# Last expert in two banks, spikes' squares and roots reordered, no variance in the output test, operands at other addresses

**Profiler page.** The page is one execution under the profiler, slowest core; times in us unless marked ns, Lnnn a source line. Parts: engine busy times, 40 slices in busy tenths (PEclk is TensorE's granted clock), DMA queues, the critical chain, the costliest instruction groups (busy, mean ns, idle before and its releaser), DMA issues.

```text
span 193.8 us, 4360 instructions; the slowest of 8 cores (191.8 to 193.8 us)
## 1 busy us (share of the span) xinstructions
PE 188.2 (97%) x1542; PEld 177.0 (91%) x1542; DVE 147.8 (76%) x460; ACT 95.5 (49%) x265; POOL 77.8 (40%) x94
## 2 busy tenths in 40 slices
PE   7999999999999999999999999999999989999993
PEld 5889998999898999999999999999988777999992
DVE  1288777899698778958979867989878966677853
ACT  3166454640550334552467747657475421676550
POOL 5110496001031056948655854146541611253620
PEclk9999999999999999999999999999999999998999
DMA  5999634000000005342000000000000000000000
GB/s 114 197 323 320 218 110 108 5 0 0 3 2 3 0 7 159 109 110 59 0 0 3 0 0 3 2 2 3 0 0 3 0 0 5 0 0 5 0 0 27
DMA packets 5383, 9.20 MB, mean 47 GB/s; under 512 B 754, under 2 KB 2162, under 8 KB 5362
## 3 DMA queue, kind: packets, MB, share of 16 engines
q1 hardware_dynamic: 5074, 8.83, 16.1%
q10 hardware_dynamic: 288, 0.10, 0.2%
HBM read 8.80 MB, written 0.13 MB: 46 GB/s over the span
## 4 chain that ended last, share of the span: by engine, by line
PE 94%; DVE 2%; issue 1%; POOL 1%; ACT 0%; DVEq 0%; POOLq 0%
PE bank L413 89%; PE bank L1335 3%; PE bank L561 1%; PE bank L628 0%; DVE x_own L1368 0%; POOL rstd L462 0%; ACT gw L1079 0%; DVE x_own L1350 0%; PE bank L556 0%; PE bank L753 0%; PE bank L550 0%; DVE fired L1089 0%; DVE stats L503 0%; PE bank L771 0%; DVE x_own L1109 0%
## 5 line engine op out<-in xcount | busy, mean ns | idle before, releaser
L413 PE MATMUL bank<-xT_hi,w_hi 128*128 128x256 f32 x162 | 48.9, 302 | 0.0
L1267 ACT ACTIVATE hid<-bank,cols 128x256 f32<-128x256 f32 x96 | 38.8, 477 | 18.3 <-PE bank L413 18.2
L413 PE MATMUL bank<-xT_lo,w_hi 128*128 128x256 f32 x162 | 45.3, 280 | 0.0
L413 PE MATMUL bank<-xT_hi,w_lo 128*128 128x256 f32 x162 | 45.3, 280 | 0.0
L1286 POOL TENSOR_TENSOR h_lo<-hid,h_hi 128x512 fp32r<-128x512 f32 x21 | 30.8, 1466 | 35.4 <-DVE h_hi L1276 35.4
L413 PEld LDWEIGHTS bank<-xT_hi,w_hi 128*128 128x128 f32 x162 | 30.7, 190 | 0.2 <-issue 0.2
L413 PEld LDWEIGHTS bank<-xT_hi,w_lo 128*128 128x128 f32 x162 | 30.8, 190 | 0.0
L413 PEld LDWEIGHTS bank<-xT_lo,w_hi 128*128 128x128 f32 x162 | 30.7, 190 | 0.0
L413 PE MATMUL bank<-idle_rows 128*128 128x256 bf16 x209 | 29.2, 292 | 1.2 <-POOL idle_rows L1587 1.1
L1161 ACT ACTIVATE s_buf<-bank 128x256 f32<-128x256 f32 x44 | 16.9, 384 | 25.5 <-PE bank L413 25.3
L1276 DVE CAST h_hi<-hid 128x512 fp32r<-128x512 f32 x44 | 23.3, 539 | 7.2 <-ACT hid L1267 3.8
(11 more groups left out here) (184 smaller groups left out, 332.3 us busy)
## 6 DMA issues: line engine op xcount, KB each, us to landing
raw<-in_w SPq DMA_DIRECT2D x16, 256.0 KB, 2.9
rows<-in_rows SPq DMA_DIRECT2D x1, 836.5 KB, 11.3
gw<-in_w SPq DMA_DIRECT2D x1, 512.0 KB, 8.4
w_down<-in_w SPq DMA_DIRECT2D x1, 448.0 KB, 9.9
gw<-in_w SPq DMA_DIRECT2D x1, 384.0 KB, 7.9
gw<-in_wt SPq DMA_DIRECT2D x1, 320.0 KB, 9.9
x<-in_x SPq DMA_DIRECT2D x2, 128.0 KB, 3.0
gw<-in_w SPq DMA_DIRECT2D x2, 128.0 KB, 4.7
```

What stands on the lines that cost most here:

```text
L413: return nc.tensor.matmul(dst, lhsT, rhs, start=start, stop=stop)
L1267: nc.scalar.activation(half_of(hid[:, G % HIDS, :], k), half_of(UP[G % 2], k), ACT.Silu, bias=cols[:, t:t + 1]).then_inc(m_silu, 1)
```

**Starting point.**

- time, median of 3 runs: 194.51 us (194.34 to 194.52)
- the profiled execution's own time: 195.55 us
- its span on the slowest core (core 7): 193.8 us (the cores: 191.8 to 193.8 us)
- TensorE matmul busy: 188.2 us, 97%
- VectorE, ScalarE, GpSimd busy: 147.8 us (76%), 95.5 us (49%), 77.8 us (40%)
- share of TensorE in the chain that ended last: 94%
- filler matmuls (`idle_rows`): 209, busy 29.2 us

**Computes.**

```python
x = x + 0.5 * _L0_ffn_ref(_layernorm(x), ...)
x = x + _L0_attn_ref(_layernorm(x), ...)
x = x + 0.5 * _L0_ffn_ref(_layernorm(x), ...)
x = x + 0.5 * _L1_ffn_ref(_layernorm(x), ...)      # calls 0 and 1 of the second feed-forward
x = x + _L1_attn_ref(_layernorm(x), ...)           # spikes
x = x + 0.5 * _L1_ffn_ref(_layernorm(x), ...)      # call 2

# _L1_attn_ref
Q = (layer_norm(query @ Wq.T + bq, gq, betaq) >= 1.0)   # K and V alike: spikes
...
out = einsum(attn * scale, V) >= 0.5
out = layer_norm(out @ Wo.T + bo, go, betao) >= 1.0     # the output test

# _L1_ffn_ref, 8 experts, top 2 of them weighted by comb
h = silu(einsum('td,edh->eth', flat_x, w1) + b1)
y = einsum('eth,ehd->etd', h, w2) + b2
flat_out = einsum('etd,te->td', y, comb)
```

**Change tried.** The last expert's second 128 tokens go to another bank (`UP[0]`), and its final down products are ordered by token tile, with a semaphore (`m_rows`) for the first; its bias additions move ahead. For the spikes, VectorE squares Q of tile 0 where it squared Q of tile 1, ScalarE's squares are divided 2 and 3 where they were 3 and 2, and the roots of chunk 0 stand together ahead of norm 9. The output test has no variance step: ScalarE squares x + sqrt(eps), and 1/P goes into the level, which is prepared earlier. Two groups of filler matmuls go. The pads change so that all tiles behind them stand at other addresses.

```diff
-FIRE_STEPS = [("bias 0", 1), ("bias 1", 1), ("square 1", 1), ("scaled 0", 1), ("scaled 1", 1), ("spikes 0", 3), ("spikes 1", 3)]
-SQUARES_S = [(1, 2, 0), (2, 1)]
+FIRE_STEPS = [("bias 0", 1), ("square 0", 1), ("bias 1", 1), ("scaled 0", 1), ("scaled 1", 1), ("spikes 0", 3), ("spikes 1", 3)]
+SQUARES_S = [(1, 2), (2, 1, 0)]
...
-LOOK_V = ends([("heads", 1), ("fire", 1), ("squares", 1), ("variance", 1), ("spikes", T), ("add", 1)])
+LOOK_V = ends([("heads", 1), ("fire", 1), ("squares", 1), ("spikes", T), ("add", 1)])
...
-        ["stats", "moments"], ["bias 0", "bias 1", "square 1", "scaled 0", "scaled 1"],
-        ["fire", "squares", "variance", "spikes", "add"], ["stats", "moments", "norm"], [""] * IDLE_EARLY, [""] * IDLE_FREE]
+        ["stats", "moments"], ["bias 0", "square 0", "bias 1", "scaled 0"],
+        ["fire", "squares", "spikes", "add"], ["stats", "moments", "norm"], [""] * IDLE_EARLY, [""] * IDLE_FREE]
...
+AHEAD_OF_LAST1 = {1: LAST - 2, 2: LAST - 1}
...
 TENSOR_ORDER
-    down1.1:13 up1.1:15 sum1.1:6 down1.1:14-15 norm.9:0 fire.1:0-1 look.0:0 idle.1:0-1 idle.2:0-4 look.0:1-9 idle.3:0-4
+    down1.1:13 up1.1:15 sum1.1:6 down1.1:14-15 norm.9:0 fire.1:0-1 look.0:0 idle.1:0-1 idle.2:0-3 look.0:1-9 idle.3:0-3
 SCALAR_ORDER
-    up1.1:13-14 sum1.1:5-6 up1.1:15 fire.0:0-1 norm.9:0 fire.1:0-1 look.0:0-3 norm.10:0 up1.2:0-6 route.6:0 sum1.2:0
-    up1.2:7-8 sum1.2:1 up1.2:9-10 sum1.2:2 up1.2:11-12 sum1.2:3-4 up1.2:13 sum1.2:5 up1.2:14 sum1.2:6 up1.2:15""")
+    up1.1:13-14 sum1.1:5 fire.0:0 sum1.1:6 up1.1:15 fire.0:1 norm.9:0 fire.1:0-1 look.0:0-3 norm.10:0 up1.2:0-6 route.6:0 sum1.2:0
+    up1.2:7-8 sum1.2:1 up1.2:9-10 sum1.2:2 up1.2:11-12 sum1.2:3-4 up1.2:13 sum1.2:5 up1.2:14-15 sum1.2:6""")
 VECTOR_ORDER
-    down1.1:18-20 sum1.1:4 fire.0:0-1 sum1.1:5 fire.0:2-4 sum1.1:6 last1.1:1 sum1.1:7 norm.9:0-1 fire.0:5 fire.1:0-1
-    fire.0:6 fire.1:2-6 look.0:0-1 own.0:1 rows.0:3 look.0:2-5 norm.10:0-3 down1.2:0-2 route.6:0-3 down1.2:3 down1.2:5
+    down1.1:18-20 sum1.1:4 last1.1:1 fire.0:0-2 sum1.1:5 fire.0:3-4 sum1.1:6 fire.0:5 sum1.1:7 norm.9:0-1 fire.0:6
+    fire.1:0-6 look.0:0-1 own.0:1 rows.0:3 look.0:2-4 norm.10:0-3 down1.2:0-2 route.6:0-3 down1.2:3 down1.2:5
...
-    down1.2:13 sum1.2:1 down1.2:15-17 last1.2:0 sum1.2:2 down1.2:18-20 sum1.2:3-6 last1.2:1 sum1.2:7""")
+    down1.2:13 sum1.2:1 down1.2:15-17 last1.2:0 sum1.2:2 down1.2:18-20 sum1.2:3-5 last1.2:1 sum1.2:6-7""")
 GPSIMD_ORDER
-    out.0:6 norm.7:0 down1.0:0-3 split1.0:30-31 down1.0:4-6 down1.1:0-4 norm.8:0 down1.1:5-6 fire.0:0 norm.9:0 fire.0:1
+    out.0:6 norm.7:0 down1.0:0-3 split1.0:30-31 down1.0:4-6 down1.1:0-4 norm.8:0 down1.1:5-6 fire.0:0-1 norm.9:0
...
-        var = sb("var", [P, HALVES, 3 * T])
+        root_eps = sb("root_eps", [P, 1])
...
-        sb("to_line_of_x", [P, 72])
+        sb("to_line_of_x", [P, 16])
...
-            if t == 1:
-                pool.wait_ge(fires[c]["vector"], FIRE_V["square 1"])
+            pool.wait_ge(fires[c]["vector"], FIRE_V["square 0"])
...
-                nc.scalar.activation(squares[0][:, cut(t)], out_sum[:, cut(t)], ACT.Square,
+                nc.scalar.activation(squares[0][:, cut(t)], out_sum[:, cut(t)], ACT.Square, bias=root_eps[:, :],
...
             elif k == 3:
-                dve.wait_ge(look["scalar"], T + 1 + T)
-                nc.vector.tensor_scalar(var[:, 0, 0:T], square_sum[:, 0, 0:T], 1.0 / P, EPS, ALU.mult, ALU.add).then_inc(v, 1)
-            elif k == 4:
-                dve.wait_ge(v, LOOK_V["variance"])
+                dve.wait_ge(v, LOOK_V["squares"])
                 dve.wait_ge(rows_done, len(ROWS_V))
                 for t in range(T):
+                    dve.wait_ge(look["scalar"], T + 1 + t + 1)
                     nc.vector.scalar_tensor_tensor(
-                        out=so[:, t, :], in0=rows[:, R_BETA + 3 * P:R_BETA + 4 * P], scalar=var[:, 0, t:t + 1],
+                        out=so[:, t, :], in0=rows[:, R_BETA + 3 * P:R_BETA + 4 * P], scalar=square_sum[:, 0, t:t + 1],
...
+        def rows_bank(X, t):
+
+            return (Y1[X % 2], UP[0])[t][:, 0:P]
...
-                for k in range(2):
+                def down_rows(k, q):
                     t = 2 * g + k
                     w2 = raw1[:, (W1_PIECES - 1) % W1_RING, t % Q1 * P:(t % Q1 + 1) * P]
-                    for q in range(T):
-                        last = mm(half_of(Y1[X % 2], 0)[:, cut(q)], half_of(hid[:, G % HIDS, :], k)[:, cut(q)], w2,
-                                  t % Q1 == 0 and q == 0, t % Q1 == Q1 - 1 and q == T - 1)
-                last.then_inc(m_down, 1)
+                    return mm(rows_bank(X, q), half_of(hid[:, G % HIDS, :], k)[:, cut(q)], w2, t % Q1 == 0, t % Q1 == Q1 - 1)
+
+                if g % 2 == 0:
+                    for k in range(2):
+                        for q in range(T):
+                            last = down_rows(k, q)
+                    last.then_inc(m_down, 1)
+                    return
+                for q in range(T):
+                    for k in range(2):
+                        last = down_rows(k, q)
+                    last.then_inc(m_down if q == T - 1 else m_rows, 1)
                 return
...
-            dve.wait_ge(m_x, T * (E * j + LAST))
+            dve.wait_ge(m_x, T * (E * j + AHEAD_OF_LAST1[j]))
...
             for t in range(T):
-                nc.vector.scalar_tensor_tensor(out=rows_[:, t, :], in0=y[:, cut(t)],
+                if in_rows(X) and t < T - 1:
+                    dve.wait_ge(m_rows, (T - 1) * WHOLE_CALLS1.index(j) + t + 1)
+                elif in_rows(X):
+                    dve.wait_ge(m_down, G1 * j + 2 * e + 2)
+                nc.vector.scalar_tensor_tensor(out=rows_[:, t, :], in0=y[t],
```

More of the change, by code:

```diff
@@ L305, in macaron @@
         RING = 3
-        sb("to_line_of_hidden", [P, 64])
+        sb("to_line_of_s_buf", [P, 64])
         s_buf = sb("s_buf", [P, 2, W])
@@ L388, in macaron @@
             sem, ["f_spread", "f_up", "f_silu", "f_hp", "f_h", "f_down", "f_x"])
-        m_up, m_silu, m_hi, m_lo_v, m_lo_p, m_down, m_y, m_turn, m_x, m_last, x_own_done = map(
-            sem, ["m_up", "m_silu", "m_hi", "m_lo_v", "m_lo_p", "m_down", "m_y", "m_turn", "m_x", "m_last", "x_own_done"])
+        m_up, m_silu, m_hi, m_lo_v, m_lo_p, m_down, m_y, m_turn, m_x, m_last, m_rows, x_own_done = map(
+            sem, ["m_up", "m_silu", "m_hi", "m_lo_v", "m_lo_p", "m_down", "m_y", "m_turn", "m_x", "m_last", "m_rows",
+                  "x_own_done"])
         def steps_done(name, engines):
@@ L1073, in look_scalar @@
                 return
+            act.wait_ge(set_up, 8)
             act.wait_ge(look["tensor"], LOOK_T.index("project") + 1)
             act.wait_ge(fires[0]["scalar"], sum(map(len, SQUARES_S)))
-            act.wait_ge(fires[0]["vector"], FIRE_V["square 1"])
+            act.wait_ge(fires[0]["vector"], FIRE_V["square 0"])
             act.wait_ge(fires[0]["gpsimd"], T)
             for t in range(T):
-                nc.scalar.activation(squares[0][:, cut(t)], out_sum[:, cut(t)], ACT.Square,
+                nc.scalar.activation(squares[0][:, cut(t)], out_sum[:, cut(t)], ACT.Square, bias=root_eps[:, :],
                                      accum_out=square_sum[:, 0, t:t + 1]).then_inc(look["scalar"], 1)
@@ L1356, in sum1_vector @@
             rows_ = x_own if j == CALLS1 - 1 else chunk(c)
+            if j in WHOLE_CALLS1 and e >= AHEAD_OF_LAST1[j]:
+                dve.wait_ge(m_last, (1 + T) * (WHOLE_CALLS1.index(j) + 1))
             if in_rows(X):
-                dve.wait_ge(m_down, G1 * j + 2 * e + 2)
-                dve.wait_ge(m_last, (1 + T) * (WHOLE_CALLS1.index(j) + 1))
-                y, gate = half_of(Y1[X % 2], 0), last_gate[:, c]
+                dve.wait_ge(m_x, T * X)
+                y, gate = [rows_bank(X, t) for t in range(T)], last_gate[:, c]
             else:
@@ L1365, in sum1_vector @@
                     wait_gates(dve, CALLS0 + j)
-                y, gate = half_of(SPREAD, 0), gate_of[:, c, :, e]
+                y, gate = [half_of(SPREAD, 0)[:, cut(t)] for t in range(T)], gate_of[:, c, :, e]
             for t in range(T):
-                nc.vector.scalar_tensor_tensor(out=rows_[:, t, :], in0=y[:, cut(t)],
+                if in_rows(X) and t < T - 1:
[3 more added lines that the diff above has]
+                nc.vector.scalar_tensor_tensor(out=rows_[:, t, :], in0=y[t],
                                                scalar=gate[:, t:t + 1], in1=rows_[:, t, :],
@@ L1495, in rows_vector @@
                 level = rows[:, R_BETA + 3 * P:R_BETA + 4 * P]
-                nc.vector.tensor_tensor(level, level, level_size, ALU.mult).then_inc(rows_done, 1)
+                nc.vector.scalar_tensor_tensor(out=level, in0=level, scalar=1.0 / P, in1=level_size,
+                                               op0=ALU.mult, op1=ALU.mult).then_inc(rows_done, 1)
             else:
@@ L1594, in _ @@
             nc.gpsimd.memset(half[:, :], 0.5).then_inc(set_up, 1)
```

(1 more changed line is left out.)

**Estimate beforehand.** The prediction took TensorE to bound the kernel (busy 97% of the span, 94% of the chain). Its terms, 0.3 + 0.57 + 0.45 + 0.65 = 1.97 us, gave 192.6 us, between 191.6 and 193.7 us 8 times in 10.

**Effect.** The edit saved 0.74% of the run time.

The changed kernel takes 193.12 us (median of 6 runs, 192.84 to 193.99) against 194.51 us before: 1.39 us or 0.7% less, with a ratio of 0.9926 (95% interval 0.9908 to 0.9944).

The account below looks back on a forecast made before the run.

Parts of the forecast that it names:

- The end of the last expert in call 1: End of call 1's last expert: with the second 128 rows in their own bank, first rows' addition runs under TensorE, hiding 0.3 us.
- The filler: Stage of the spikes: 35 filler matmuls (3.98 us) delay the products; five fewer save 0.57 us, with VectorE relieved too.
- The output test: Output test: variance (0.18 us) and its hand-over go, first comparison runs under ScalarE's second square; 0.45 us saved.
- The tail: Kernel's end: bias additions (0.62 us) move ahead of the seventh expert, only one 0.3 us addition follows TensorE; 0.65 us saved.
- the overlap: Kernel's end: the first last addition runs under the products of the second half, so only one of 0.3 us follows TensorE.
- The addresses: Nearly all operands: shifted addresses taken as zero; if each of 1542 matmuls were 2 ns slower, 3.1 us, giving 195.7 us.

**Why the prediction held, and which of its terms were too large.**

The main cause of the measured 1.39 us is four short pieces taken off the one chain: in the traces 0.28 us at the end of call 1 (an addition now runs under TensorE's products), 0.52 in the stage of the spikes (five filler matmuls fewer, and VectorE's last spikes 0.32 us sooner), 0.22 in the output test (no variance step, a comparison under a square) and 0.51 in the tail (mainly the bias additions moved ahead), 1.53 us in all. The prediction was 1.97 us from the same four places, 192.6 us; 193.12 lies inside the range of 191.6 to 193.7. Two terms came out near their size and two were too large, by 0.23 and 0.14 us. The 0.14 us between the traces' sum and the medians lies within the interval of the medians.

**The end of the last expert in call 1: 0.3 us forecast, 0.28 measured.** The stretch from the seventh expert's transpositions to those of x went from 2.64 to 2.36 us. The gain was put down to the second bank, which lets VectorE add the first 128 rows under TensorE's second half. On core 7 that addition now starts at 148.68, 0.21 us before the last products end at 148.89; before the change it started as they ended. But the bank is not the only condition: with one bank again this stretch grows by 0.38 us, and with the bias additions put back just ahead of the last ones by 0.45. Either alone loses the gain, and the change spends 0.07 us of it on a block of spikes that now stands ahead of the last additions. The prediction gave neither the early bias nor the block of spikes a part in this term, so that its size came out is in part luck.

**The filler: 0.57 us forecast, 0.52 measured.** The step was that TensorE works off 35 filler matmuls one behind the other and that five fewer let the real products start 0.57 us sooner, VectorE keeping up. With the group put back the stretch from the last transpositions of x to `fired`, the comparison behind the attention, is 8.19 us on all cores, as before, against 7.67. The Trainium skill ("TensorE: Matmul & The Clock Gate", section "Step-by-step: what each phase is for") says that the matmuls themselves stay in program order and only weight loads are pulled ahead; the trace agrees, as with the group put back products whose spikes were ready up to 0.9 us before stood behind filler. The size was slightly off: 3.98/35 = 114 ns counts the last matmul's way through the array, while from start to start the filler takes 109 ns, so five are 0.55 us. That VectorE keeps up needed the other half of the change: taking the group out of the kernel before shortened the stretch by only 0.20 us (194.31 us), since its last spikes end 6.86 us after the transposition. With the spikes' old order put back into the changed kernel they end at 6.95 us and the stretch is 8.09. The new order brings that to 6.54 us, and 6.54 + 1.13 = 7.67 is what is measured; the filler alone would have allowed 8.19 - 0.55 = 7.64. Filler and VectorE are now 0.03 us apart, and VectorE is the later, so taking out more filler here should gain nothing until the spikes come earlier.

**The output test: 0.45 us forecast, 0.22 measured. This step failed.** It had two parts: the variance goes (0.18 us and its hand-over, about 0.2), and the first comparison runs under ScalarE's second square (0.25). The squares themselves were left at their old cost. Core 7 before the change:

```profile
159.38 0.28 ACT L1079 ACTIVATE gw<-bank 128x128 f32<-128x128 f32 x1
159.46 0.42 DVE L1095 TENSOR_TENSOR gw<-gw,bank 128x256 f32<-128x256 f32 x1 [0.42 <-ACT gw L1072]
159.80 0.20 ACT L1079 ACTIVATION_READ_ACCUMULATOR gw<-bank 128x1 f32 x1
160.25 0.61 DVE L1103 SCALAR_TENSOR_TENSOR gw<-rows,var,gw 128x128 f32<-128x128 f32 x2
```

and after it, ScalarE:

```profile
158.20 0.37 ACT L1081 ACTIVATE gw<-bank,root_eps 128x128 f32<-128x128 f32 x1
158.47 0.19 ACT L1081 ACTIVATION_READ_ACCUMULATOR gw<-bank,root_eps 128x1 f32 x1
158.56 0.36 ACT L1081 ACTIVATE gw<-bank,root_eps 128x128 f32<-128x128 f32 x1
158.81 0.20 ACT L1081 ACTIVATION_READ_ACCUMULATOR gw<-bank,root_eps 128x1 f32 x1
```

and VectorE:

```profile
158.23 0.42 DVE L1097 TENSOR_TENSOR gw<-gw,bank 128x256 f32<-128x256 f32 x1 [0.43 <-ACT gw L1073]
158.79 0.61 DVE L1103 SCALAR_TENSOR_TENSOR gw<-rows,square_sum,gw 128x128 f32<-128x128 f32 x2
```

Both parts came. The second comparison starts 0.27 us after the first, at 159.06, and so 0.05 us after the second sum is ready (159.01); before it was 0.51 us (160.51 after 160.00). That is about 0.45 us less, as forecast. What the forecast left out is that ScalarE became slower: the square with the constant as its bias takes 0.37 us where it took 0.28, so from the first square's start to the second sum it is 0.81 us instead of 0.62, and the squares begin 0.05 us later behind TensorE's projection (0.93 us after its start instead of 0.88). Together 0.24 us are lost again, and about 0.22 remain.

A second limit stands at the same place. The first comparison also needs VectorE's product of |x| and x, which is ready at 158.65, with the first sum at 158.66; in the kernel before it was ready 0.12 us ahead of the second sum and hid. Squares as short as before could therefore have let the comparison start at 158.69 at best and not at 158.79, a gain of at most 0.1 us (an estimate from the 0.04 us between one operation's end and the next one's start in these rows). No run tried the squares or the product by itself.

**The tail: 0.65 us forecast, 0.51 measured; a term over-sized.** The step was that the bias additions leave the end and that only one addition of 0.3 us follows TensorE's last product. With the bias additions put back the tail grows by 0.43 us, with one bank again by 0.14: the bias is the larger part. By the rows of before that step is worth 0.61 us (191.47 - 190.56 - 0.3); the forecast's 0.65 had 0.04 more without a row. What failed is the overlap. On core 7 of the changed kernel the moved bias additions end at 187.50. The seventh expert's transpositions start at 186.94, and its additions could have begun 0.46 us behind, at 187.40, as they did before; they begin at 187.54. VectorE then has four additions to do, 0.6 us a pair, and the last pair starts as TensorE's products end (188.24 and 188.25), so two additions follow them and not one. The 0.14 us that were missed are this late start. A part of the change that the prediction didn't price is ScalarE's order at the end: TensorE's last products no longer wait 0.17 us for ScalarE and end 1.31 us after the transpositions' start instead of 1.52. The last addition starts 1.57 us after that point and waits for the products, so by this estimate the old order would have cost next to nothing with the two banks; no run shows it.

**The addresses: zero forecast, zero found.** The strongest way to a slower kernel was that the new addresses slow each matmul. With the addresses of before the changed kernel takes 192.93 us and the median of every stretch is the same within 0.04 us.

**The clock: it did not move.** Ten filler matmuls fewer left the granted clock at 0.998 or 1.000 on all cores of the profiled execution, the level of 2.4 GHz.

**What to carry to other kernels.**

Filler on the engine that bounds the kernel is not free where it is queued ahead of real work: compare the end of the filler with the time its successor's input is ready, and price each group so: one (0.52 us) was dear here and the next free, and the dear one was worth only 0.20 us until VectorE's spikes came sooner. When a step is folded into another, price what the other becomes: the constant that replaced the variance made both squares 0.09 us longer. A wait on two inputs shortens only to the second of them, so list both before moving one. And two small moves that free the same engine at the same moment can each be worth the whole gain when taken away, so their prices taken one by one don't add up (0.38 and 0.45 us for a gain of 0.28).

**What the runs showed of the hardware.**

- ScalarE's square of 128 x 128 takes 0.37 us with a bias read from memory, 0.28 us without (same shape, same source bank). The Trainium skill ("ScalarE: Activation LUTs", section "What ACT_TABLE_LOAD costs") says that each per-partition pointer operand adds about 93 ns. The trace agrees, with 0.09 us.
- Shifting nearly all operands of TensorE to other addresses left the up products' matmuls at the same means (301, 278 and 278 ns on core 0 in the kernel before and in the changed one, 301, 279 and 278 in the changed one with the old addresses).
- Filler matmuls of 128x256 in bf16 follow each other every 109 ns, while the row of 35 lasts 3.98 us (114 ns each): the last one's way through the array is in it.
- Short stretches taken from mark to mark on one core repeat to 0.05 us over the cores of a run, while the medians of the runs carry an interval of about 0.35 us to either side.
